# Three PSUM banks shared in another way, and a new order of the steps of a four-layer graph network

**Profiler page.** How to read it: one execution, slowest core, us unless ns; L and a number is a source line. 1 busy time by engine, 2 the same in 40 slices (tenths; PEclk the granted TensorE clock), 3 DMA queues, 4 the chain that set the end, 5 groups by cost and what they waited for, 6 DMA issues and landing times.

```text
span 1115.1 us, 24156 instructions
## 1 busy us (share of the span) xinstructions
PE 1033.9 (93%) x7936; PEld 988.3 (89%) x7936; DVE 748.3 (67%) x3192; ACT 839.3 (75%) x2539; POOL 748.1 (67%) x1010
## 2 busy tenths in 40 slices
PE   2679999999999999999999999999999999999863
PEld 2578999999999999999999999999999999999862
DVE  3776776667777766677777766777777666776531
ACT  2467787887877778878777788787777887777652
POOL 2465778667677776676777766766777766677652
PEclk9889999999999999999999999999999999999995
DMA  6200000001001100000000110000000000000000
GB/s 198 81 20 20 20 30 29 21 20 30 10 30 29 30 29 30 20 29 11 30 30 29 30 30 20 29 11 30 30 29 30 30 19 21 21 11 11 11 10 19
DMA packets 40413, 32.61 MB, mean 29 GB/s; under 512 B 2528, under 2 KB 40032, under 8 KB 40160
## 3 DMA queue, kind: packets, MB, share of 16 engines
q1 hardware_dynamic: 39712, 30.55, 8.7%
q10 hardware_dynamic: 576, 0.52, 0.2%
HBM read 22.68 MB, written 8.39 MB: 28 GB/s over the span
## 4 chain that ended last, share of the span: by engine, by line
PE 82%; ACT 6%; POOL 6%; DVE 4%; issue 2%; DMA 1%; SPq 0%; ACTq 0%; DVEq 0%; POOLq 0%
PE bank_c L680 25%; PE bank_d L856 16%; PE bank_b L680 14%; PE bank_d L680 10%; PE bank_a L680 7%; PE bank_c L811 3%; ACT p_t L1108 1%; PE bank_c L673 1%; PE bank_d L896 1%; PE bank_c L824 1%; ACT elu L1131 1%; POOL h_l L489 1%; PE bank_b L697 1%; POOL elu L510 1%; POOL o_l L500 1%
## 5 line engine op out<-in xcount | busy, mean ns | idle before, releaser
L1088 ACT COPY proj<-bank_c 128x344 f32<-128x344 f32 x192 | 86.5, 450 | 127.7 <-PE bank_c L680 127.5
L489 POOL TENSOR_TENSOR h_l<-h_s,h_h 128x512 fp32r<-128x512 f32 x128 | 161.5, 1292 | 5.1 <-ACT h_h L1120 5.1
L680 PE MATMUL bank_c<-p_t,proj 128*128 128x128 f32 x1024 | 139.2, 281 | 12.3 <-ACT p_t L1108 10.5
L680 PEld LDWEIGHTS bank_c<-p_t,proj 128*128 128x128 f32 x1024 | 124.0, 191 | 23.6 <-ACT p_t L1108 16.5
L1512 DVE SCALAR_TENSOR_TENSOR h_s<-elu,bank_c 128x512 f32<-128x512 f32 x128 | 87.8, 686 | 63.8 <-POOL elu L510 63.8
L483 POOL TENSOR_TENSOR p<-p,rsum 128x512 f32<-128x512 f32 x64 | 66.7, 1042 | 92.9 <-DVE rsum L1505 92.9
L428 POOL TENSOR_TENSOR norm_rstd<-norm_var_eps,half_c 128x2 f32<-128x2 f32 x160 | 110.4, 696 | 6.3
L856 PE MATMUL bank_d<-wo_h,h_l 128*128 128x258 f32 x512 | 106.2, 289 | 1.0 <-DVE norm_y L1547 0.9
L510 POOL TENSOR_SCALAR elu<-elu 128x512 f32<-128x512 f32 x128 | 79.5, 622 | 35.7 <-ACT elu L1113 35.5
L856 PE MATMUL bank_d<-wo_l,h_h 128*128 128x258 f32 x512 | 102.7, 282 | 0.0
L856 PE MATMUL bank_d<-wo_h,h_h 128*128 128x258 f32 x512 | 102.6, 282 | 0.0
(11 more groups left out here) (181 smaller groups left out, 3291.8 us busy)
## 6 DMA issues: line engine op xcount, KB each, us to landing
xt_s<-x_t_in_dram SPq DMA_DIRECT2D x64, 128.0 KB, 2.3
x<-x_in_dram SPq DMA_DIRECT2D x32, 256.0 KB, 2.7
out_dram<-result SPq DMA_DIRECT2D x32, 256.0 KB, 2.4
wh_stage<-wh_in_dram SPq DMA_DIRECT2D x4, 256.0 KB, 3.7
proj<-ah_in_dram SPq DMA_DIRECT2D x1, 1024.0 KB, 7.4
h_s<-wo_in_dram SPq DMA_DIRECT2D x1, 1024.0 KB, 7.2
p_t<-ff_in_dram SPq DMA_DIRECT2D x2, 256.0 KB, 7.0
p<-w_t_in_dram SPq DMA_DIRECT2D x1, 512.0 KB, 4.4
```

What stands on the lines that cost most here:

```text
L489: pool.tensor_tensor(h_l[:, h, :, :, :], h_s[:, h, :, :, :], h_h[:, h, :, :, :].bitcast(F32), ALU.subtract).then_inc(h_lo, 1)
L680: last = nc.tensor.matmul(dst, left, right, start=(k == 0), stop=(k == len(pairs) - 1 and not open_end))
L1088: nc.scalar.copy(proj3[:, b, third * FILL:(third + 1) * FILL], bank_c1[:, 0:FILL]).then_inc(head_proj_kept, 1)
```

**Starting point.**

| what | value |
|---|---|
| time, median of 3 runs | 1116.02 us (1114.41 to 1116.51) |
| the profiled execution | 1116.94 us, span 1115.1 us |
| TensorE (PE) busy | 1033.9 us, 93% |
| ScalarE (ACT) busy | 839.3 us, 75% |
| VectorE (DVE) busy | 748.3 us, 67% |
| GpSimd (POOL) busy | 748.1 us, 67% |
| mean granted TensorE clock | 0.981 of full speed |

**Reference program.**

```python
def reference(x, adj, ...):                       # x: 64 x 128 x 256, adj: 128 x 128
    x = _layernorm(x + L0(x)); x = _layernorm(x + L1(x))
    x = _layernorm(x + L2(x)); x = _layernorm(x + L3(x))
    return x
# L0: Wh = x @ W; softmax over adj of leaky(e_src[i] + e_dst[j]); attn @ Wh
# L1: the same with W of 256 x 128, its result beside h = x @ W
# L2: deg * (x @ Wi + b) + adj @ (x @ Wj)
def L3(x):
    h = elu(_gat_heads(x, adj, W_heads, a_heads))  # 4 heads of 256
    out = elu(_gat_heads(h, adj, W_out, a_out))
    y = relu(out @ w1 + b1) @ w2 + b2 + out
    return _layernorm(y) * ln_gamma + ln_beta
```

**Modification.** The output of the feed-forward part (d_ff2, and norm3 behind it) goes to bank_a0 in place of bank_d1. The convolution's projection (b_conv_project, and norm2 behind it) goes to bank_a1 in place of bank_b1. The transposes of x3 (c_transpose) go to bank_d1 in place of bank_c0. The scores of L0 go to bank_a1 in place of bank_a0, and the first of the six parts of the head projection goes to bank_c0 in place of bank_c1. The waits on semaphores follow. The lists of steps of all five engines are put in a new order with new lags; the amount of work of every kind is the same.

```diff
@@ -37,6 +37,9 @@
...
+CONV_AFTER_A = 1
+OUT_AFTER_A = 4
+
 FILL_ORDER = [(b, 0) for b in range(G)] + [(b, k) for b in range(G) for k in range(1, THIRDS)]
@@ -79,7 +82,7 @@
...
 EARLY, LATE = 4, 28
-LAST_LAG = 11
+LAST_LAG = 12
@@ -144,8 +147,10 @@
...
-            def __init__(self, name, slope, scores, probs, tops, proj, width):
+            def __init__(self, name, slope, scores, probs, tops, proj, width, shared=False):
                 self.slope = slope
+                self.shared = shared
+                self.label = name
                 self.scores = [scores[:, b * P:(b + 1) * P] for b in range(G)]
@@ -202,7 +208,7 @@
...
         x1 = sb("x1", [P, G, D])
-        att0 = Attention("att0", SLOPE_L0, bank_a0, bank_a1[:, 0:G * P], bank_a1, proj0, D)
+        att0 = Attention("att0", SLOPE_L0, bank_a1, bank_a1[:, 0:G * P], bank_a1, proj0, D, shared=True)
         rsum0 = sb("rsum0", [P, G])
@@ -215,7 +221,7 @@
...
         att1 = Attention("att1", SLOPE_L1, bank_b0, bank_b0[:, G * P:2 * G * P], bank_b1, proj1, F1)
-        norm1, norm2 = Norm("norm1", bank_b0), Norm("norm2", bank_b1)
+        norm1, norm2 = Norm("norm1", bank_b0), Norm("norm2", bank_a1)
         mix1 = bank_b0[:, 0:G * F1].rearrange("p (b f) -> p b f", b=G)
@@ -248,7 +254,7 @@
...
         x3_b = sb("x3_b", [P, 2 * G, D])
-        norm3, norm4 = Norm("norm3", bank_d1), Norm("norm4", on_act=True)
+        norm3, norm4 = Norm("norm3", bank_a0), Norm("norm4", on_act=True)
         result = sb("result", [P, G, D])
@@ -702,9 +708,11 @@
...
                 pe.wait_ge(lo0, s.n)
-                if s.again:
-                    pe.wait_ge(norm0.done, s.before)
                 for b, dst in enumerate((bank_a0, bank_a1)):
+                    if s.again and b == 0:
+                        pe.wait_ge(norm0.done, s.before)
+                    if s.before > CONV_AFTER_A and b == 1:
+                        pe.wait_ge(norm2.done, s.before - CONV_AFTER_A)
                     product(dst[:, 0:D + 2], parts(lambda c: xt0_h[:, c, b, :], lambda c: xt0_l[:, c, b, :],
@@ -718,6 +726,8 @@
...
             def a_mix(s):
+                if s.n > OUT_AFTER_A:
+                    pe.wait_ge(norm4.summed, s.n - OUT_AFTER_A)
                 pe.wait_ge(att0.kept, s.n)
@@ -734,9 +744,9 @@
...
                     pe.wait_ge(w1_in, 16)
+                if s.again:
+                    pe.wait_ge(conv_lo, s.before * G - 1)
                 pe.wait_ge(xt1_kept, s.n)
-                if s.again:
-                    pe.wait_ge(norm2.done, s.before)
                 for b in range(G):
@@ -772,7 +782,9 @@
...
                 pe.wait_ge(conv_lo, s.n * G - (G - 1 - b))
-                last = product(bank_b1[:, b * D:(b + 1) * D],
+                if b == 0:
+                    pe.wait_ge(att0.kept, min(s.n + CONV_AFTER_A, UNITS))
+                last = product(bank_a1[:, b * D:(b + 1) * D],
                                parts(lambda k: conv_h[:, b, k[0], k[1], :], lambda k: conv_l[:, b, k[0], k[1], :],
@@ -781,10 +793,10 @@
...
             def c_transpose(s):
+                if s.third:
+                    pe.wait_ge(relu_made, s.two_before)
                 pe.wait_ge(norm2.done, s.n)
-                if s.again:
-                    pe.wait_ge(h_made, s.before * H - 1)
-                transpose_x(x3, bank_c0).then_inc(xt3, 1)
+                transpose_x(x3, bank_d1).then_inc(xt3, 1)
@@ -792,13 +804,14 @@
...
                     pe.wait_ge(lo3, s.n)
+                if k < 2:
                     if s.again:
-                        pe.wait_ge(h_made, s.before * H)
+                        pe.wait_ge(h_made, s.before * H - 1 + k)
                 else:
...
                 cols = slice(third * FILL, (third + 1) * FILL)
-                product(bank_c1[:, 0:FILL],
+                product((bank_c1 if k else bank_c0)[:, 0:FILL],
                         parts(lambda c: xt3_h[:, c, b, :], lambda c: xt3_l[:, c, b, :],
@@ -845,8 +858,8 @@
...
                         pe.wait_ge(o_made, s.before)
-                elif s.again:
-                    pe.wait_ge(norm4.summed, s.before)
+                else:
+                    pe.wait_ge(lo3, min(s.n + 1, UNITS))
                 for h in range(H):
@@ -886,117 +899,120 @@
...
+                pe.wait_ge(proj0_kept, min(s.n + OUT_AFTER_A, UNITS))
                 pe.wait_ge(relu_lo, s.n)
...
                     rows = slice(b * P, (b + 1) * P)
-                    product(bank_d1[:, b * D:(b + 1) * D],
+                    product(bank_a0[:, b * D:(b + 1) * D],
                             parts(lambda c: relu_h[:, c, rows], lambda c: relu_l[:, c, rows],
...
                     for c in range(DC):
-                        last = nc.tensor.matmul(bank_d1[:, b * D + c * P:b * D + (c + 1) * P], o_s[:, c, rows],
+                        last = nc.tensor.matmul(bank_a0[:, b * D + c * P:b * D + (c + 1) * P], o_s[:, c, rows],
                                                 ident[:, :], is_transpose=True, start=False, stop=(c == DC - 1))
@@ -1006,7 +1022,7 @@
...
-                act.wait_ge(att.maxing, s.n * 3 - 2)
+                act.wait_ge(att.maxing, s.n * 3 if att.shared else s.n * 3 - 2)
                 for b in range(G):
@@ -1078,7 +1094,7 @@
...
                     act.wait_ge(head_proj, s.before * FILLS)
-                nc.scalar.copy(flat(xt3_h), bank_c0[:, :]).then_inc(hi3, 1)
+                nc.scalar.copy(flat(xt3_h), bank_d1[:, :]).then_inc(hi3, 1)
@@ -1086,7 +1102,7 @@
...
                 nc.scalar.copy(proj3[:, b, third * FILL:(third + 1) * FILL],
-                               bank_c1[:, 0:FILL]).then_inc(head_proj_kept, 1)
+                               (bank_c1 if k else bank_c0)[:, 0:FILL]).then_inc(head_proj_kept, 1)
@@ -1466,7 +1476,7 @@
...
                 dve.wait_ge(conv_out, s.n)
-                nc.vector.tensor_tensor(norm2.y[:, :, :], bank_b1[:, :].rearrange("p (b f) -> p b f", b=G),
+                nc.vector.tensor_tensor(norm2.y[:, :, :], bank_a1[:, :].rearrange("p (b f) -> p b f", b=G),
                                         x2_b[:, :, :], ALU.add).then_inc(norm2.summed, 1)
@@ -1478,7 +1488,7 @@
...
                 dve.wait_ge(hi3, s.n)
-                nc.vector.tensor_tensor(flat(xt3_l), bank_c0[:, :], flat(xt3_h).bitcast(F32), ALU.subtract)\
+                nc.vector.tensor_tensor(flat(xt3_l), bank_d1[:, :], flat(xt3_h).bitcast(F32), ALU.subtract)\
                     .then_inc(lo3, 1)
```

More of the change, by code:

```diff
@@ L598, in turn @@
[L598 to L609, removed]
@@ new lines, in turn @@
+                u.early(2, a_gate)
+                u.late(5, c_head_low, 3)
+                u.main(5, c_head_low, 2)
+                u.main(5, c_head_low, 3)
+                u.main(6, variance_eps, norm3)
+                u.late(7, variance_eps, norm4)
+                u.late(3, variance_eps, norm1)
+                u.early(6, variance_eps, norm3)
+                u.at(3, low_heads, 1)
+                u.main(3, variance_eps, norm1)
+                u.at(2, low_heads, 0)
+                u.early(6, rstd, norm3)
@@ new lines, in turn @@
+                u.late(3, rstd, norm1)
+                u.main(3, rstd, norm1)
+                u.late(7, rstd, norm4)
+                u.main(6, rstd, norm3)
+                u.early(3, b_low)
+                u.at(3, low_l2)
+                u.main(2, a_gate)
+                u.main(1, a_low)
+                u.main(3, b_low)
+                u.main(3, b_bias)
+                u.early(3, b_bias)
+                u.late(2, a_gate)
+                u.late(7, shift, norm4)
+                u.late(6, variance_eps, norm3)
@@ new lines, in turn @@
+                u.late(1, a_low)
+                u.late(3, b_low)
+                u.early(4, c_bias)
+                u.at(4, c_normalise, 0)
+                u.late(3, b_bias)
+                u.early(2, variance_eps, norm0)
+                u.late(5, d_normalise)
+                u.main(2, variance_eps, norm0)
+                u.late(2, variance_eps, norm0)
+                u.main(2, rstd, norm0)
+                u.early(6, variance_eps, norm4)
+                u.early(2, rstd, norm0)
+                u.early(5, d_normalise)
@@ new lines, in turn @@
+                u.at(4, low_out_columns)
+                u.late(2, rstd, norm0)
+                u.late(6, rstd, norm3)
+                u.main(5, d_normalise)
+                u.late(4, c_normalise, 1)
+                u.main(4, c_bias)
+                u.main(4, c_normalise, 1)
+                u.late(5, d_elu_less)
+                u.late(4, c_bias)
+                u.early(1, a_low)
+                u.early(4, c_normalise, 1)
+                u.main(5, d_elu_less)
+                u.early(3, variance_eps, norm2)
@@ new lines, in turn @@
+                u.early(5, d_elu_less)
+                u.late(3, variance_eps, norm2)
+                u.main(3, variance_eps, norm2)
+                u.late(5, d_output_low)
+                u.main(3, rstd, norm2)
+                u.early(6, rstd, norm4)
```

(323 more changed lines are left out.)

530 lines of the change are left out of this document (106 added, 424 removed).

**Estimate beforehand.** The prediction took TensorE to bound the kernel. From 1116 us it took 8 for the covered wait, added 1 for shared banks and took 2 for the end, with the start at zero: 1107 us, range 1097 to 1117 us.

**After the run.** Run time went down by 1.3%.

The changed kernel takes 1101.53 us (median of 4 runs, 1100.81 to 1101.90) against 1115.6 us before, a ratio of 0.9871 with a 95% interval of 0.9856 to 0.9887: 14.1 us faster. The profiled execution has a span of 1099.0 us, 16.1 us less than the one before. The work is the same (7936 matmuls), and TensorE is still what bounds it.

The account below looks back on a forecast made before the run.

Parts of the forecast that it names:

- the covered wait: Middle turns, first head mixing waiting for ScalarE's copy p_t: b_project placed there covers it, 8 of 10.5 us won.
- the end: Second output projection at the end no longer waits for norms of the unit before in bank_d1: about 2 us won.
- the start: Start-up: unit two's L0 projection comes later, the first unit gets through earlier; counted as zero, some us either way.
- the part that the banks play: Middle: shared bank_a0, bank_a1, bank_d1 add waits costing 1 us; owners have 4 us or more of other TensorE work.
- at most 83% busy in the middle: Two middle stretches: all engines other than TensorE, which matter only where they keep TensorE waiting.
- can win back only idle time: TensorE's products stay the same, so gains are limited to idle time: about 6.4 us in 670 middle us, some in start-up.
- The extra cover: Before the first head mixing: b_project's eight products take 1.06 us, about 0.6 us more cover than the transposes give.

**Why the prediction was right, and where its terms were off.**

The prediction was 1107 us with a range of 1097 to 1117 us; the kernel took 1101.5 us. The direction and the main mechanism held. The terms for the covered wait, the end and the start were mis-sized, and the part that the banks play was wrong.

**The main cause.** Each middle turn of the old kernel had TensorE wait for ScalarE's copy of the transposed head weights p_t, because only four short transposes (b_transpose) stood between the last weight transposes and the head mixing. The change puts the eight products of b_project there. With this placement undone in the middle turns of the changed kernel (b_scores and two ScalarE copies moved back with it), the middle turn went from 31.40 back to 31.84 us (31.83 in the old kernel) and the time to 1113.3 us, a ratio of 0.9968 to the old kernel in place of 0.9871, so that some 11 of the 14.1 us hang on it. So the step of the prediction that named this wait and its cover was right. (I wrote that the other engines are at most 83% busy in the middle; the rows give 81%, 268.0 of 330 us for ScalarE, which changes nothing.)

**Its size.** I wrote that the change can win back only idle time, 6.4 us in 670 us of the middle, and took 8 us from the 10.5 us that the list of waits gave for the whole span. The measured worth is 0.43 us in each of 24 middle turns, 10.3 us by the turns and 10.8 us by the two ratios (0.0097 of 1116 us); in the 21 turns of those 670 us it is 9.0 us, more than all the idle time that the profile drew. The list counts only the idle time between the drawn end of one matmul and the start of the next. By starts, the four transposes before the wait took 0.89 us (623.39 to 624.28), and 0.35 or 0.36 us where nothing waits behind them (610.68 to 611.03 in the changed kernel, 630.85 to 631.21 with the order alone changed): 0.54 us lost, of which the profile shows 0.29 as idle. The extra cover is the same 0.54 us by starts, since the eight products take 0.89 us (613.40 to 614.29) against 0.35 us; I had put it at 0.6 us. The Trainium skill, in Perfetto Trace Analysis, section "Tensor Engine Instruction (MATMUL, LD_WEIGHTS)", says that the profiler estimates the end of a matmul and does not observe it; these rows agree, as the drawn 0.60 us of the four transposes run past the start of the next group wherever nothing waits.

**The reason given for it.** I wrote as if b_project could stand there by the order alone, and counted the banks only as a cost of 1 us, with 4 us or more between one owner of a bank giving it up and the other needing it. The runs show something else. With the new order alone in the old kernel, b_project waited 0.82 us a turn for norm2 to leave bank_b1, and the kernel took 1135.8 us, 1.8% more. With norm2 moved to bank_a1 alone it took 1115.4 us, no change. With the changed kernel's norm2 put back into bank_b1 it took 1264.8 us in a single run, with a wait of 3.0 us in each turn. The bank move is worth nothing in the time by itself, and the order needs it. The cost of 1 us for shared banks did not come: from 300 to 850 us of the changed kernel's span, the profile's list of TensorE's waits is empty. But the slack is less than the 4 us I took: norm2 leaves bank_a1 at 616.54 us and the L0 projection writes it at 617.12, 0.6 us later. The other bank moves were not undone one by one, so what each is worth is not shown. The Trainium skill, in Perfetto Trace Analysis, section "Matmuls", advises to rotate independent groups of matmuls through different PSUM banks so that emptying one overlaps the next group. Here that paid only under the order that makes use of it: in the old order it changed nothing (1115.4 against 1115.9 us in that batch), and in the new one its lack cost the wait of 3.0 us a turn.

**What both together still lacked.** Bank and order together in the old kernel gave 1122.1 us. Its b_scores waited 0.31 us a turn for a ScalarE copy that still stood behind other work, and its first feed-forward product started 0.06 us after its input o_l was ready (627.75 and 627.69 us), so that this chain too had nothing left to give. The change also moves that copy forward, and puts the L0 projection ahead of the first feed-forward product. With the feed-forward product put ahead of the L0 projection and nothing else altered, the changed kernel took 1143.5 us, as TensorE waited 0.68 us for o_l and 0.46 us for the L0 copy in each turn. So the gain is one wait covered, and other moves keep new waits from taking its place. That these two moves are all that the old kernel with bank and order lacks is not shown: no run added them to it, and the moved copy was not tested by itself.

**The end.** I took 2 us off because the last output projection no longer waits for the norms of the unit before. In the chain that ended last of the old kernel, GpSimd's last h_l, the other input of this step, is done at 1079.71 us, and the projection ends at 1084.83 us (a start of 1081.69 and 3.14 us):

```profile
1075.96 3.75 POOL h_l L489 x3
```

In the changed kernel the wait for the norms is gone:

```profile
1063.17 1.29 POOL h_l L495
1064.51 3.90 PE bank_d L869 x30
```

From the end of the last h_l to the end of the projection it is 5.1 us before and 3.9 us after (1064.46 to 1068.41), so the move won 1.2 us there, near the 0.95 us for which TensorE had been idle before the step. The 2 us came from adding up the steps that it waited for, and GpSimd's 0.70 us of these (from 1079.94 us) ran while TensorE still worked, until 1080.75 us. But the last h_l is itself 0.8 us later, counted from the last b_mix (62.1 in place of 61.3 us), for which no run shows a cause. From the last b_mix to the end of the projection that leaves 66.4 us before (1018.40 to 1084.83) and 66.1 us after (1002.33 to 1068.41): 0.3 us in place of 2, and nothing of it is left at the end of the span.

**The start and the last turns.** I counted the start as zero, with the first unit let through earlier. It is not: its b_mix starts at 42.22 us in place of 38.35. But by the fifth unit the profile is 4.2 us ahead. Of the delay, 3.1 us lie before the first matmul (15.77 in place of 12.70 us). ScalarE's timeline of the changed kernel shows why: the cast of the feed-forward weights now stands first and waits for its DMA, and the two casts that the first matmul needs stand behind it.

```profile
12.62 0.62 ACT L1198 CAST ff_h<-p_t 128x512 fp32r<-128x512 f32 x1 [8.71 <-DMA p_t<-ff_in_dram]
13.14 0.62 ACT L1174 CAST w_h<-w_s 128x516 fp32r<-128x516 f32 x1
13.67 0.61 ACT L1056 CAST xt_h<-xt_s 128x512 fp32r<-128x512 f32 x1
```

What the start wins lies behind that, and the bank move has a part in it. TensorE of the old kernel waits once for bank_b1, at 58.01 us, until norm2 of the first unit is done:

```profile
PE bank_b L680 <- DVE x L1397: 3.9, 1, 3.9
```

With the bank alone moved in the old kernel this wait is gone, the same products start at 52.74 us, and the profile is 3.8 us ahead at the fifth unit. With norm2 put back into bank_b1 in the changed kernel, TensorE waits for it twice in the start, 3.6 us at 60.85 and 2.8 us at 87.88 us. Even so the time of the old kernel with the bank moved did not differ (ratio 0.9993); 1.8 us of the lead are lost again behind the last b_mix, and for the rest one profile of each kernel is too little, as times of the old kernel alone spread from 1113.8 to 1120.0 us in that batch. How the start's 4.2 us divide between bank, order and clock is open: the granted clock was lower in the changed kernel from 30 to 60 us (0.62 in place of 0.82) and higher from 60 to 100 us (1.00 in place of 0.92).

The four last turns took 126.75 us in place of 129.15 us. With the placement undone in the middle turns they stayed at 126.7 us, and with the bank of norm2 alone moved in the old kernel at 129.1 us, so that gain belongs to the lists for the last units or to the other bank moves.

**What to carry to other kernels.**

Where one engine is 99% busy, look for the step that stands between a hand-over to a slow partner and its return, and ask whether it is long enough: four transposes were too short by half a microsecond, eight products were not. Before moving a longer step there, look up what holds its buffer; a PSUM bank still in use by the chain before turned a like move in the old kernel into a loss of 1.8%. And after a cover is moved, something else has lost its own: follow each chain to its next reader before counting the gain.

**What the runs showed of the hardware.**

A wait of 3.0 us on TensorE cost more than itself. In the changed kernel with norm2 back in bank_b1, the eight products of b_project after such a wait took 2.10 us in place of 1.06, and the c_mix behind them 1.92 us in place of 1.06; some 6 us later, from 496.1 us on, groups had their usual times again. The granted clock was 0.50 from 489.6 to 495.0 us. From 453 to 491 us, about one turn, it was 0.90:

```profile
453.00:491.00 38.00, 34.91 (x252) 34.02 (x252) 22.99 (x97) 26.25 (x79) 23.11 (x31) 0.90 0.08 22
...
650.00:688.00 38.00, 34.55 (x273) 33.66 (x273) 26.03 (x106) 28.49 (x86) 26.04 (x36) 1.00 0.08 22
```

Twice the duration is what the lower of the two levels, 1.2 GHz, gives against 2.4 GHz. This is why turns of 37.5 us came out where 3.2 us of waiting on top of 31.4 us should have given 34.6 us. In two turns of the same run, from 674.8 to 744.0 us, the clock stayed at 1.00 although each had the same wait of 3.03 us, and they took 34.6 us each. What decides whether the clock falls after such a wait is not shown. The Trainium skill, in TensorE: Matmul & The Clock Gate, section "HAM oscillation — how this bites in real kernels", describes a matmul kernel in which the engine's waits for its data bring the clock back to half speed again and again. This run agrees for most of its turns, with waits of 3.0 us for a bank, and in the two turns just named it does not.
